# First step's bias added by a TensorE product, fewer warm-up pairs, and new engine orders in a gated-scan and channel-mix kernel

### Which function is being tuned?

```python
# x: (2, 2048, 256), float32
g = sigmoid(einsum('bld,d->bl', x, Wg[0]) + bg[0])
h_t = (1 - g_t) * h_(t-1) + g_t * x_t                    # a scan over the tokens
x = layernorm(x + einsum('bld,ed->ble', H, Wout) + bout)
x_prev = concatenate([zeros, x[:, :-1, :]], axis=1)
xr = mu_r * x + (1.0 - mu_r) * x_prev
xk = mu_k * x + (1.0 - mu_k) * x_prev
r = sigmoid(einsum('btc,dc->btd', xr, W_r))
k_act = square(relu(einsum('btc,dc->btd', xk, W_k)))
x = layernorm(x + r * einsum('btc,dc->btd', k_act, W_v))
```

### What was edited?

The first step's bias is no longer added by GpSimd. One row of the bias, twice, is loaded into partition 0 of a zeroed tile, and a product of a tile of ones with it (`bias_first`) opens the accumulation of the first step's projection. A second such product (`bias_spread`) and a copy by ScalarE fill the bias tile from which GpSimd makes the four rows, in place of the transfer that spread it. Five pairs of `keep_warm` in front become three, the pairs further on go from eight to five, and the orders of calls of all five engines are rearranged over the whole kernel (two loads change places as well). The orders are shown only at their beginnings.

```diff
+        bias_row = sb("bias_row", [P, 2, C])
+        ones = sb("ones", [P, P])
...
-        s_bias_first = sem("s_bias_first")
+        s_ones = sem("s_ones")
+        s_row_zero = sem("s_row_zero")
+        s_bias_spread = sem("s_bias_spread")
+        s_bias = sem("s_bias")
...
-            load_xT(4); load_x(5); load_xT(5); load_xT(6); load_x(6); load_xT(7); load_x(7); store(0); store(1)
+            load_xT(4); load_xT(5); load_x(5); load_xT(6); load_x(6); load_xT(7); load_x(7); store(0); store(1)
...
             def bias_rows():
-                pool.wait_ge(s_bout, 16)
+                pool.wait_ge(s_bias, 1)
                 gp.tensor_copy(bias_tiles[:, :, :], bias[:, :, :].to_broadcast([P, TILES, C])).then_inc(s_bias_tiles, 1)
-
-            def bias_first(p):
-                pool.wait_ge(s_bout, 16)
-                pool.wait_ge(s_x[0], 16)
-                tile = x_tok[0][:, tiles(p), :]
-                gp.tensor_tensor(tile, tile, bias[:, :, :].to_broadcast([P, 2, C]), ALU.add).then_inc(s_bias_first, 1)
 
...
-            bias_rows(); gated(0, 1); bias_first(0); bias_first(1); add_bias(1); small1(0, 0); gated(1, 0)
-            gated(1, 1); small1(0, 1); weight_low(0); add_bias(2); gated(2, 0); gated(2, 1); hid_low(2, 0)
-            hid_low(2, 1); small1(1); gated(3, 0); gated(3, 1); weight_low(1); add_bias(3); add_bias(4)
-            hid_low(3, 0); hid_low(3, 1); res2(0, 0); small1(2); gated(4, 0); gated(4, 1); add_bias(5)
...
+            weight_low(0); gated(0, 1); bias_rows(); small1(0, 0); gated(1, 0); gated(1, 1); add_bias(1)
+            add_bias(2); weight_low(1); small1(0, 1); gated(2, 0); gated(2, 1); add_bias(3); hid_low(2, 0)
+            hid_low(2, 1); small1(1); gated(3, 0); add_bias(4); gated(3, 1); weight_low(2); res2(0, 0)
+            hid_low(3, 0); hid_low(3, 1); small1(2); gated(4, 0); add_bias(5); gated(4, 1); res2(0, 1)
...
+            def bias_copy():
+                act.wait_ge(s_bias_spread, 1)
+                sc.activation(bias[:, 0, :], wg_bank[:, C:2 * C], ACT.Copy).then_inc(s_bias, 1)
...
-            act.dma_start(bias[:, 0, :], bout.rearrange("(a n) -> a n", a=1).to_broadcast([P, C])).then_inc(s_bout, 16)
+            act.wait_ge(s_row_zero, 1)
...
-            gate_all(0, 0); decay(0, 0); gate_all(0, 1); decay(0, 1); gate_all(1); weight_high(0); decay(1)
-            norm1(0, 0); norm1(0, 1); gate_cols(2); shift(0, 0); norm1(0, 2); gate_all(2); norm1(0, 3); decay(2)
-            gate_cols(3); shift(0, 1); hid_high(2, 0); relu(0, 0); hid_high(2, 1); square(0, 0); weight_high(1)
...
+            gate_all(0, 0); decay(0, 0); weight_high(0); gate_all(0, 1); decay(0, 1); bias_copy()
+            weight_high(1); gate_all(1); decay(1); norm1(0, 0); norm1(0, 1); gate_cols(2); weight_high(2)
+            shift(0, 0); gate_all(2); decay(2); norm1(0, 2); gate_cols(3); norm1(0, 3); relu(0, 0)
+            hid_high(2, 0); square(0, 0); hid_high(2, 1); shift(0, 1); gate_all(3); decay(3); norm1(1, 0)
...
+                if s == len(WIDE_LOGITS):
+
+                    dve.wait_ge(s_bias, 1)
...
-                    dve.wait_ge(s_bias_first, p + 1)
+                    dve.wait_ge(s_x[0], 16)
...
+            v.memset(bias_row[:, :, :], 0.0).then_inc(s_row_zero, 1)
+            v.memset(ones[:, :], 1.0).then_inc(s_ones, 1)
...
-            gated(0, 0); scan(0, 0); scan(0, 1); res1(0, 0); stats1(0, 0); dot(2, 0); dot(2, 1); res1(0, 1)
-            stats1(0, 1); scan(1, 0); scan(1, 1); mix(0, 1, 0); dot(3, 0); mix(0, 0, 0); dot(3, 1); res1(1, 0)
-            scan(2, 0); scan(2, 1); stats1(1, 0); res1(1, 1); mix(0, 1, 1); stats1(1, 1); dot(4, 0); dot(4, 1)
...
+            gated(0, 0); scan(0, 0); res1(0, 0); stats1(0, 0); scan(0, 1); dot(2, 0); dot(2, 1); scan(1, 0)
+            res1(0, 1); scan(1, 1); mix(0, 1, 0); stats1(0, 1); mix(0, 0, 0); dot(3, 0); dot(3, 1); res1(1, 0)
+            scan(2, 0); scan(2, 1); res1(1, 1); stats1(1, 0); stats1(1, 1); dot(4, 0); mix(0, 1, 1); dot(4, 1)
...
+            def bias_spread():
+                pe.wait_ge(s_ones, 1)
+                pe.wait_ge(s_bout, 16)
+                t.matmul(wg_bank[:, C:2 * C], ones[:, :], bias_row[:, 0, :], start=True, stop=True).then_inc(s_bias_spread, 1)
+
+            def bias_first(p):
+
+                pe.wait_ge(s_ones, 1)
+                pe.wait_ge(s_bout, 16)
+                if p == 1:
+                    pe.wait_ge(s_res1, 1)
+                t.matmul(attn_bank[:, :], ones[:, :], flat(bias_row), start=True, stop=False)
...
-                                            start=(n == 0 and h == 0), stop=(n == len(parts) - 1 and h == HALVES - 1))
+                                            start=(s != FIRST and n == 0 and h == 0),
+                                            stop=((s != FIRST or k % 2 == 1) and n == len(parts) - 1 and h == HALVES - 1))
...
-            keep_warm(); keep_warm(); keep_warm(); keep_warm(); keep_warm(); logits(0, 0); logits(0, 1)
-            keep_warm(); keep_warm(); attn(0, 0); logits(1); wg_rows(); attn(0, 1); keep_warm(); keep_warm()
-            transpose_y(0, 0); keep_warm(); keep_warm(); keep_warm(); spread(2); attn(1, 0); transpose_y(0, 1)
-            keep_warm(); k_prod(0, 0); attn(1, 1); spread(3); r_prod(0, 0); v_prod(0, 0); attn(2, 0)
...
+            keep_warm(); keep_warm(); keep_warm(); logits(0, 0); bias_first(0); logits(0, 1); wg_rows()
+            attn(0, 0); bias_spread(); logits(1); keep_warm(); keep_warm(); bias_first(1); attn(0, 1)
+            transpose_y(0, 0); keep_warm(); keep_warm(); keep_warm(); spread(2); attn(1, 0); k_prod(0, 0)
+            attn(1, 1); transpose_y(0, 1); spread(3); v_prod(0, 0); attn(2, 0); r_prod(0, 0); k_prod(0, 1)
...
```

More of the change, by code:

```diff
@@ L354, in _ @@
             pool.wait_ge(s_const, 2)
-            bias_rows(); gated(0, 1); bias_first(0); bias_first(1); add_bias(1); small1(0, 0); gated(1, 0)
-            gated(1, 1); small1(0, 1); weight_low(0); add_bias(2); gated(2, 0); gated(2, 1); hid_low(2, 0)
-            hid_low(2, 1); small1(1); gated(3, 0); gated(3, 1); weight_low(1); add_bias(3); add_bias(4)
-            hid_low(3, 0); hid_low(3, 1); res2(0, 0); small1(2); gated(4, 0); gated(4, 1); add_bias(5)
[L359 to L365, removed]
+            weight_low(0); gated(0, 1); bias_rows(); small1(0, 0); gated(1, 0); gated(1, 1); add_bias(1)
+            add_bias(2); weight_low(1); small1(0, 1); gated(2, 0); gated(2, 1); add_bias(3); hid_low(2, 0)
+            hid_low(2, 1); small1(1); gated(3, 0); add_bias(4); gated(3, 1); weight_low(2); res2(0, 0)
+            hid_low(3, 0); hid_low(3, 1); small1(2); gated(4, 0); add_bias(5); gated(4, 1); res2(0, 1)
+            hid_low(4, 0); add_bias(6); hid_low(4, 1); small1(3); gated(5, 0); gated(5, 1); add_bias(7)
+            res2(1, 0); hid_low(5, 0); hid_low(5, 1); res2(1, 1); small2(0); gated(6, 0); gated(6, 1); small1(4)
+            res2(2, 0); small2(1); res2(2, 1); hid_low(6, 0); r_low(4, 0); hid_low(6, 1); small1(5); r_low(4, 1)
+            res2(3, 0); gated(7, 0); gated(7, 1); small2(2); res2(3, 1); hid_low(7, 0); r_low(5, 0); small1(6)
+            r_low(5, 1); res2(4, 0); hid_low(7, 1); res2(4, 1); small1(7, 0); small2(3); r_low(6, 0)
+            r_low(6, 1); small2(4); small1(7, 1); res2(5, 0); res2(5, 1); small2(5); res2(6, 0); res2(6, 1)
+            small2(6); small2(7, 0); small2_tile(2); small2_tile(3)
         @block.scalar
@@ L496, in _ @@
             act.dma_start(col[:, :], cols).then_inc(s_col, 16)
-            act.dma_start(bias[:, 0, :], bout.rearrange("(a n) -> a n", a=1).to_broadcast([P, C])).then_inc(s_bout, 16)
+            act.wait_ge(s_row_zero, 1)
+            act.dma_start(bias_row[0:1, :, :], bout.rearrange("(a b n) -> a b n", a=1, b=1).to_broadcast([1, 2, C])).then_inc(s_bout, 16)
             act.wait_ge(s_col, 16)
             act.wait_ge(s_omm, 1)
-            gate_all(0, 0); decay(0, 0); gate_all(0, 1); decay(0, 1); gate_all(1); weight_high(0); decay(1)
@@ L501, in _ @@
-            norm1(0, 0); norm1(0, 1); gate_cols(2); shift(0, 0); norm1(0, 2); gate_all(2); norm1(0, 3); decay(2)
-            gate_cols(3); shift(0, 1); hid_high(2, 0); relu(0, 0); hid_high(2, 1); square(0, 0); weight_high(1)
-            gate_all(3); decay(3); sig_r(0, 0); weight_high(2); norm1(1, 0); norm1(1, 1); relu(0, 1)
-            shift(1, 0); hid_high(3, 0); sig_r(0, 1); gate_cols(4); square(0, 1); hid_high(3, 1); shift(1, 1)
-            carry(2); mixed_high(1, 0); gate_all(4); mixed_high(1, 1); decay(4); norm1(2, 0); sig_r(1, 0)
@@ L506, in _ @@
[L506 to L520, removed]
@@ L521, in _ @@
-            norm2(5, 0); relu(7, 1); square(7, 1); norm2(5, 1); sig_r(7, 1); norm2(6, 0); norm2(6, 1)
-            norm2(7, 0); norm2(7, 1)
+            gate_all(0, 0); decay(0, 0); weight_high(0); gate_all(0, 1); decay(0, 1); bias_copy()
+            weight_high(1); gate_all(1); decay(1); norm1(0, 0); norm1(0, 1); gate_cols(2); weight_high(2)
```

(84 more changed lines are left out.)

### What did one profiled run look like?

One profiled execution on the slowest core, in us unless ns is written; L12 is line 12 of the kernel. 1 busy time (PEld: TensorE's weight loads), 2 busy tenths in 40 slices (PEclk: granted clock), 3 DMA queues, 4 the chain that ended last, 5 costly groups with the idle time before them and its releaser, 6 DMA issues.

```text
span 134.9 us, 2438 instructions
## 1 busy us (share of the span) xinstructions
PE 123.7 (92%) x722; PEld 110.0 (82%) x722; DVE 109.5 (81%) x210; ACT 103.6 (77%) x208; POOL 102.1 (76%) x143
## 2 busy tenths in 40 slices
PE   5959969999999999999999999999989899999920
PEld 5856859889999899889988999898988798989810
DVE  0087797999989997999998989899969966594791
ACT  3040765996887988999997999799977979995680
POOL 2068999479998998969898988987879720877561
PEclk9999999999999999999999999999999999999995
DMA  3899999995699270440009200030400040004237
GB/s 102 210 361 363 359 274 360 312 312 192 168 208 213 63 136 0 78 83 0 0 2 207 104 0 2 31 129 0 155 0 0 5 155 0 0 0 165 85 133 249
DMA packets 13325, 17.59 MB, mean 130 GB/s; under 512 B 768, under 2 KB 10624, under 8 KB 13312
## 3 DMA queue, kind: packets, MB, share of 16 engines
q1 hardware_dynamic: 12016, 13.63, 29.9%
q0 software_dynamic: 1008, 3.67, 14.7%
q10 hardware_dynamic: 288, 0.13, 0.6%
HBM read 9.57 MB, written 4.19 MB: 102 GB/s over the span
## 4 chain that ended last, share of the span: by engine, by line
PE 81%; POOL 6%; DMA 4%; DVE 3%; issue 2%; ACT 1%; POOLq 0%; SPq 0%; DVEq 0%
PE v_bank L847 20%; PE y_bank L836 19%; PE attn_bank L764 15%; PE k_bank L793 8%; DMA x_chan<-xT 4%; PE k_bank L816 4%; PE y_bank L782 4%; PE k_bank L803 3%; PE k_bank L811 2%; PE gate_bank L746 2%; POOL gx L292 2%; POOL x_tok L270 2%; DVE hidden L575 1%; PE y_bank L779 1%; PE k_bank L732 1%
## 5 line engine op out<-in xcount | busy, mean ns | idle before, releaser
L847 PE MATMUL v_bank<-wv,k_act 128*128 128x256 f32 x120 | 28.5, 381 | 0.5 <-issue 0.5
L847 PEld LDWEIGHTS v_bank<-wv,k_act 128*128 128x128 f32 x120 | 22.0, 190 | 3.5 <-issue 0.9
L333 POOL TENSOR_TENSOR o_tok<-o_tok,y_tok 128x512 f32<-128x512 f32 x14 | 18.4, 1321 | 2.3 <-DVE o_tok L646 2.3
L836 PE MATMUL y_bank<-wr,mixed_r 128*128 128x256 f32 x80 | 18.9, 380 | 0.0
L292 POOL TENSOR_TENSOR gx<-x_chan,gate_wide 128x512 f32<-128x512 f32 x14 | 18.6, 1359 | 0.3 <-issue 0.3
L318 POOL TENSOR_TENSOR norm<-norm,minus_half 128x4 f32<-128x4 f32 (+1 forms) x18 | 16.8, 932 | 1.5
L446 ACT ACTIVATE shifted<-y_bank,one_minus_mu 128x512 f32<-128x512 f32 x24 | 15.0, 686 | 3.6 <-PE y_bank L782 3.6
L299 POOL TENSOR_TENSOR hidden_lo<-hidden,hidden_hi 128x512 fp32r<-128x512 f32 x12 | 15.8, 1331 | 2.0 <-ACT hidden_hi L411 1.9
L836 PEld LDWEIGHTS y_bank<-wr,mixed_r 128*128 128x128 f32 x80 | 14.8, 190 | 1.9
L489 ACT ACTIVATE o_tok<-o_tok,norm 128x256 f32<-128x256 f32 x28 | 15.0, 596 | 1.4 <-POOL norm L322 1.4
L575 DVE TENSOR_TENSOR_SCAN hidden<-gate_bank,hidden,gx 128x512 f32<-128x512 f32 x12 | 14.9, 1268 | 0.0
(11 more groups left out here) (105 smaller groups left out, 316.8 us busy)
## 6 DMA issues: line engine op xcount, KB each, us to landing
x_tok<-x SPq DMA_DIRECT2D x8, 512.0 KB, 8.8
x_chan<-xT SPq DMA_DIRECT2D x7, 512.0 KB, 9.5
x_tok<-bias_tiles POOLq DMA_DIRECT2D x7, 512.0 KB, 5.2
out<-o_tok SPq DMA_DIRECT2D x7, 512.0 KB, 3.0
x_chan<-xT SPq DMA_DIRECT2D x2, 256.0 KB, 4.5
wout<-WoutT SPq DMA_DIRECT2D x1, 256.0 KB, 6.1
wk<-WkT SPq DMA_DIRECT2D x1, 256.0 KB, 8.6
wr<-WrT SPq DMA_DIRECT2D x1, 256.0 KB, 9.0
```

Source lines behind the costliest of these rows:

```text
L333: gp.tensor_tensor(pair(o_tok[s % ROW_BUFS], p), pair(o_tok[s % ROW_BUFS], p), pair(y_tok[s % ROW_BUFS], p), ALU.add).then_inc(s_res2, 1)
L836: last = t.matmul(y_bank[p][:, (k % 2) * C:(k % 2 + 1) * C], part[:, h, k * P:(k + 1) * P], w[:, h, :], start=(n == 0 and h == 0), stop=(n ...
L847: last = t.matmul(v_bank[:, (k % 2) * C:(k % 2 + 1) * C], k_act[s % 2][:, h, k * P:(k + 1) * P], wv[:, h, :], start=(h == 0), stop=(h == H ...
```

### What were the times without the change?

| | us |
|---|---|
| median of 3 runs | 137.18 (137.07 to 137.74) |
| the profiled execution's own time | 136.94 |
| its span | 134.9 |
| TensorE products busy | 123.7 (92%) |
| VectorE busy | 109.5 (81%) |
| ScalarE busy | 103.6 (77%) |
| GpSimd busy | 102.1 (76%) |

### What did the forecast say?

The prediction took TensorE to bound the kernel from 20 to 129 us, GpSimd and VectorE before. Gains of 0.8 (GpSimd), 0.2 (gate) and 0.45 (pair) less 0.4 for waits made about 1.05 us: 136.1 us, range 135.1 to 137.5 us.

### Did it help?

Change in run time: +1.9%.

| | us |
|---|---|
| median after | 139.88 (5 runs, 138.74 to 141.5) |
| median before, same comparison | 137.07 (5 runs, 136.9 to 137.74) |
| ratio | 1.019, 95% interval 1.0155 to 1.0225 |
| profiled execution after: time, span | 140.72, 138.9 |

The change made the kernel slower: by 1.9% in the ratio, by 2.8 us between the two medians. The profiled execution is one of the slower ones of the kernel after, and its mean granted clock was 0.977 where the fastest (138.74 us) had 0.991, so sizes are read from the medians too. The ratio compares fast executions alone, so the 141.5 us execution, a slow one, is in the median but not in the ratio.

The account below looks back on a forecast made before the run.

Parts of the forecast that it names:

- What bounds the kernel: From 20 us to 129 us TensorE bounds the kernel; reordering there wins only the fraction of a microsecond it idles.
- What leaves GpSimd before the second step's gated product: First 20 us: two bias adds (2.29 us) and a transfer issue leave GpSimd; of 3.4 us only 0.8 us counts.
- an earlier gate: Second step's gate, ready at 14.87 us before, may come a few tenths earlier: 0.2 us in the sum.
- The issue of the bias transfer: The issue at 13.01 us is gone from in front of the second step's gated product, counted within the 3.4 us.
- all waits of the new orders together: Short new waits after the rearrangement, anywhere in the kernel: an estimated loss of 0.4 us.
- The warm-up pairs in front: First logits start three pairs earlier; first half step over 1 us faster, most then waited away at the second step's gate.
- The warm-up pair inside the full stretch: One warm-up pair leaves the saturated part of the chain at 22.92 us: a gain of 0.45 us.
- The strongest other way: GpSimd's issues and conversion delay norm and split product; similar waits reach 2 us: about 138.2 us; slower had 0.13.

### Why was the prediction wrong?

The forecast was 136.1 us, a gain of about 1 us. The measured 139.88 us lies above the range of 135.1 to 137.5 us, and on the other side of 137.07 us than was forecast. Main cause: the rearranged GpSimd order issues the second step's (step 1's) bias transfer 4.56 us later, at 17.57 us instead of 13.01 us. It lands at 25.94 us, VectorE's residual add waits for it, and TensorE idles for 3.0 us; in the profiled execution the granted clock then falls to 0.50. Moving only this issue late in the kernel before gave 139.6 us against 136.99 us, a ratio of 1.0202 (1.0148 to 1.0255) where the whole change has 1.019. Moving only this issue early in the kernel after gave 137.9 us.

- **What bounds the kernel.** That TensorE is full from 20 us on and that reordering wins little there was right: from the end of the fourth step's gate spread to the last product the same products took 101.65 us before and 101.87 us after.
- **What leaves GpSimd before the second step's gated product.** Of 3.4 us taken away, 0.8 us was to count, and 0.2 us was given to an earlier gate. The product started 0.57 us earlier (15.10 against 15.67 us). The gate was 0.37 us earlier, but GpSimd now waited 1.77 us for the bias row to come by TensorE and ScalarE, and copied it at 12.48 us instead of 7.12 us in front of the norm and the product.
- **The issue of the bias transfer.** This step failed. The prediction counted its absence in front of the gated product as time won and did not follow who waits for the transfer; all waits of the new orders together stood in the sum with 0.4 us, an estimate without a row behind it, and this one wait measured 3.0 us. Issued at 13.01 us the transfer took 8.5 us, so it landed near 21.5 us for an add that ran at 23.66 us: 2.1 us of slack, against a shift of 4.56 us. The add in the kernel before, then in the kernel after:

```profile
23.66 0.69 DVE L588 TENSOR_TENSOR y_tok<-attn_bank,x_tok 128x512 f32<-128x512 f32 x1
```

```profile
26.03 0.69 DVE L595 TENSOR_TENSOR y_tok<-attn_bank,x_tok 128x512 f32<-128x512 f32 x1 [2.98 <-DMA x_tok<-bias_tiles]
```

The add ran 2.37 us later, though VectorE was free for it by 23.05 us. The transfer's time, about 8.4 us while the DMA engines were full, does not come from the one issued right behind it: with that one moved away, it still took 8.48 us.

- **The warm-up pairs in front.** The prediction had the first logits three pairs earlier and the first half step over 1 us faster. It miscounted: five pairs became three, so only two pairs left. And the half step gained 0.07 us: the sigmoid of the first gate started at 6.62 us instead of 6.69 us. TensorE began the first logits at 4.66 us instead of 5.54 us, 0.21 us of it a wait for their data, but their four records took 1.84 us instead of 1.03 us.
- **The warm-up pair inside the full stretch.** Its 0.45 us was in the sum, and with the gain in front of it, it did arrive: the first k product started at 21.86 us instead of 23.21 us, 1.35 us earlier, of which 0.44 us is a transposition moved behind it. This lead of 0.91 us, near the forecast 1.05 us, was then swallowed by the wait.
- **The strongest other way.** It gave 138.2 us and looked at what the transfer issues hold up on GpSimd (norms, split products), not at the transfer that comes late by standing behind others. That its side was right is luck: its mechanism and size were not.
- **The clock.** It was not in the sum. In the profiled execution (140.72 us) the granted clock fell to 0.50 behind the idle stretch, and the eight records of the projection took 3.60 us, against 1.73 us in the chain before. With the idle stretch filled by seven warm-up pairs they took 1.99 us in the timeline, and the median was 138.97 us instead of 139.88 us. About 2 us of the loss is thus the wait. The clock cost about 1.9 us in the profiled execution; its share of the median, 0.9 us by this difference, is not clear of noise, as the ratios to before (1.0190 and 1.0156) have intervals that overlap. With the issue moved late in the kernel before, the clock stayed at 1.00 in the profile and the loss was 2.4 us even so (139.29 us).

With the issue early 0.9 us was still missing against the kernel before. Filling the bias tile by the transfer again, in place of the spreading product, brought the ratio from 1.0101 on the same chip (1.0074 on another chip) to 1.0017 (0.9995 to 1.0039). That part thus belongs mostly to the bias row that now comes through TensorE. Whether the small rest of 0.0017 is anything is open, as its interval holds 1.

### What carries over to other kernels?

When an order list moves the issue of a transfer, take its time to landing from the trace of that same stretch, add it to the new issue time, and compare with the start of whoever reads the data: here 17.57 + 8.4 = 26.0 us against a reader at 23.66 us. An engine that looks relieved of work may only have passed it to a later place in the queue. Here a product in idle TensorE in place of a small transfer did not pay, as GpSimd waited for what came out of it.

### What did the runs show of the hardware that was not expected?

- The bias transfer of 512 KB for step 1, issued at 12.63 to 17.74 us beside the loads, took 8.3 to 8.6 us from issue to landing in the kernels before and after and in five of the six other runs, and 9.0 us in the sixth, the second run of the kernel after with this issue early; the quickest of the later ones took 4.6 us. Its first packet moved about 4 us after the issue (issued at 17.57 us, first packets between 21.5 and 21.75 us), while the loads kept the engines full; of a transfer issued at 47.17 us, with the engines idle, packets moved from 48.5 us on.
- The first four records of the logits took 1.84 us behind three pairs (starting at 4.66 us) and 1.03 us behind five (starting at 5.54 us), though the granted clock reads 1.00 from 4 to 6 us in both profiles. In five other runs with three pairs in front they took 1.41 to 1.91 us. Near the start the durations tell more than that row.
- The kernel with the idle stretch varied more: four of its five executions ran from 138.74 to 140.72 us with mean granted clocks of 0.991 to 0.977, the kernel before from 136.9 to 137.74 us. An idle stretch of 1.49 us, in the kernel before with the one issue moved late, left the clock at 1.00 in its profile; one of 2.98 us in the kernel after was followed by 0.66 and then 0.50.
